# Another order of GpSimd's cuts, the query copies, one score chunk and the x statistics in a fused attention and expert kernel

**Profile.** One profiled execution on the slowest core, in us unless ns is written; L12 is line 12 of the kernel. 1 busy time (PEld: TensorE's weight loads), 2 busy tenths in 40 slices (PEclk: granted clock), 3 DMA queues, 4 the chain that ended last, 5 costly groups with the idle time before them and its releaser, 6 DMA issues.

```text
span 496.5 us, 19125 instructions
## 1 busy us (share of the span) xinstructions
PE 424.4 (85%) x7987; PEld 365.8 (74%) x7987; DVE 394.8 (80%) x979; ACT 290.8 (59%) x589; POOL 176.6 (36%) x314
## 2 busy tenths in 40 slices
PE   7888788988988888989888888998888889989755
PEld 3777576787867677787867678786867778788634
DVE  4888358978888897988888797988889797977676
ACT  7455566584748467484747567384847657364310
POOL 6557133333225243333325243333425241122220
PEclk9999989999999999999999999999999999999888
DMA  7201717354462625344372735345372715300000
GB/s 259 79 24 55 193 51 185 88 152 108 131 152 80 183 88 148 95 136 122 112 172 67 181 98 145 101 130 131 110 173 69 183 59 153 85 13 14 1 11 22
DMA packets 56949, 54.11 MB, mean 109 GB/s; under 512 B 7328, under 2 KB 47136, under 8 KB 56736
## 3 DMA queue, kind: packets, MB, share of 16 engines
q1 hardware_dynamic: 46784, 43.71, 32.2%
q10 hardware_dynamic: 10080, 9.18, 6.6%
HBM read 27.64 MB, written 21.10 MB: 98 GB/s over the span
## 4 chain that ended last, share of the span: by engine, by line
PE 49%; DVE 18%; issue 13%; ACT 10%; POOL 5%; DMA 2%; SPq 1%; DVEq 0%; POOLq 0%; ACTq 0%
DVE MXR L1655 6%; PE MX L507 6%; PE PO L642 5%; ACT PT L1052 5%; PE SC L507 5%; PE BC L642 5%; PE MX L514 4%; PE SC L514 4%; PE BA L493 2%; PE BA L494 2%; PE BA L495 2%; POOL RS L2006 2%; ACT QP L1092 2%; DVE XM L1803 2%; DVE HF L1602 1%
## 5 line engine op out<-in xcount | busy, mean ns | idle before, releaser
L1655 DVE TRANSPOSE_TENSOR_REDUCE MXR<-MX 128x16 f32<-128x512 f32 x256 | 178.4, 706 | 44.2 <-PE MX L514 40.2
L1052 ACT ACTIVATE PT<-SC 128x512 f32<-128x512 f32 x248 | 146.2, 612 | 38.2 <-PE SC L514 37.4
L507 PE MATMUL SC<-Z,K 128*128 128x128 f16 x992 | 96.9, 221 | 27.5 <-ACT PT L1052 25.0
L507 PE MATMUL MX<-Z,K 128*128 128x128 f16 x1056 | 102.7, 220 | 18.0 <-DVE MXR L1655 16.7
L507 PEld LDWEIGHTS SC<-Z,K 128*128 128x128 f16 x992 | 61.9, 98 | 35.2 <-ACT PT L1052 32.5
L507 PEld LDWEIGHTS MX<-Z,K 128*128 128x128 f16 x1056 | 65.5, 98 | 25.6 <-DVE MXR L1655 24.8
L514 PE MATMUL MX<-R,TZ 128*128 128x64 f16 x1456 | 72.9, 192 | 0.0
L514 PE MATMUL SC<-R,TZ 128*128 128x64 f16 x1360 | 68.2, 192 | 0.0
L514 PEld LDWEIGHTS MX<-R,TZ 128*128 128x128 f16 x1456 | 60.5, 97 | 0.0
L514 PEld LDWEIGHTS SC<-R,TZ 128*128 128x128 f16 x1360 | 56.6, 98 | 0.0
L1991 POOL TENSOR_SCALAR OC<-OC 128x256 f16<-128x256 f32 x15 | 6.1, 404 | 125.2 <-DVE OC L1638 125.2
(11 more groups left out here) (277 smaller groups left out, 951.5 us busy)
## 6 DMA issues: line engine op xcount, KB each, us to landing
turned_q<-QP SPq DMA_DIRECT2D x28, 512.0 KB, 3.0
R<-turned_q SPq DMA_DIRECT2D x56, 256.0 KB, 4.5
K<-wide_k ACTq DMA_DIRECT2D x14, 384.0 KB, 4.6
Z<-QD ACTq DMA_DIRECT2D x56, 64.0 KB, 3.4
wide_k<-QK SPq DMA_DIRECT2D x14, 192.0 KB, 2.0
XF<-in_x SPq DMA_DIRECT2D x16, 128.0 KB, 3.4
XB<-in_x SPq DMA_DIRECT2D x16, 128.0 KB, 2.7
out<-Y SPq DMA_DIRECT2D x15, 128.0 KB, 4.8
```

Of the source, the lines that this page charges most:

```text
L507: last = mm(bank[:, P * g:P * g + P], keys_of, Z[bt.par][:, :, g, QR * lb:QR * lb + QR], start=g == 0, stop=g == NG - 1 and not groups, sk ...
L1052: copy(PT[:, rt, :, QR * lb:QR * lb + QR], score_bank(bt, n)[:, :].rearrange("p (h l) -> p h l", h=NH), ACT.Exp, scale=SCALE).then_inc(s_e ...
L1655: v.tensor_reduce(MXR[:, rt, :].rearrange("p (j g b) -> p g j b", j=4, b=8)[:, :, :, lb], MX[n % 2][:, :].rearrange("p (h l) -> p h l", l= ...
```

**Timings so far.**

| | before |
|---|---|
| time, median of 3 runs (lowest, highest) | 497.68 us (497.26, 498.52) |
| the profiled execution's own time | 498.65 us |
| its span | 496.5 us |
| instructions | 19125 |
| PE busy | 424.4 us (85%) |
| DVE busy | 394.8 us (80%) |
| ACT busy | 290.8 us (59%) |
| POOL busy | 176.6 us (36%) |
| granted clock of PE, mean | 0.985 |

**Reference program.**

```python
def attn(x):                       # x: (16, 256, 128)
    q, k, v = proj(Wq, bq), proj(Wk, bk), proj(Wv, bv)        # 16 heads of 8
    a = einsum('bhld,bhrd->bhlr', q, k) * scale
    rel = einsum('bhld,lrd->bhlr', q, dist_emb[clip(r - l, -64, 8) + 64]) * scale
    return einsum('bhlr,bhrd->bhld', softmax(a + rel), v) -> (16, 256, 128) @ Wo.T + bo
def ffn(x):
    logits = x @ gate_w.T; sel = argmax(logits); rw = sigmoid(max(logits))
    for e in range(8):
        xs = x * (rw * (sel == e))[:, None]
        out += (xs @ w_up[e].T) * silu(xs @ w_gate[e].T) @ w_down[e].T
x = x + attn(layernorm(x))
x = x + ffn(layernorm(x))
```

**Patch.** The order of the work is changed on all five engines; no operation is added or taken away.

- SP: in the sequence of the first batches, the load of the maxima of x1 goes in front of the load of R of x2.
- PE: score chunk 0 stands in front of the second half of gate and up, score chunk 1 behind the first maximum chunk; both selections of the queries come later.
- ACT: the first exponential stands in front of the scaling of the gates; the copies of the queries (QP and QD) come two chunks later, the second norm one chunk later, the first norm three places sooner.
- DVE: the statistics of x (two operations each for statistics and aggregate) stand behind maxima 5 and 6 instead of 10 and 11.
- GpSimd: the hidden rows are cut in front of Q and K.

```diff
--- before.py
+++ after.py
@@ -462,8 +462,8 @@
             load_m(x0)
             write_keys(x2)
             write_queries(x2)
+            load_m(x1)
             load_r(x2)
-            load_m(x1)
             load_xf(Batch(0, 4))
             load_xb(x1)
             write_keys(x3)
@@ -850,27 +850,27 @@
                 values(i1)
                 gate_up(m2, 0)
                 project_qk(i2)
+                score_chunk(i0, 0)
                 gate_up(m2, 1)
                 max_chunk(i1, 0)
+                score_chunk(i0, 1)
                 max_chunk(i1, 1)
-                score_chunk(i0, 0)
-                score_chunk(i0, 1)
                 max_chunk(i1, 2)
                 project_out(m1)
                 score_chunk(i0, 2)
                 max_chunk(i1, 3)
-                queries(i2, 0)
                 score_chunk(i0, 3)
                 h_turn(m2)
                 max_chunk(i1, 4)
                 score_chunk(i0, 4)
+                queries(i2, 0)
                 max_chunk(i1, 5)
                 score_chunk(i0, 5)
                 max_chunk(i1, 6)
                 score_chunk(i0, 6)
-                queries(i2, 1)
                 max_chunk(i1, 7)
                 score_chunk(i0, 7)
+                queries(i2, 1)
                 max_chunk(i1, 8)
                 score_chunk(i0, 8)
                 down(m2)
@@ -1293,29 +1293,30 @@
                 turned_x1(i2)
                 values(i1)
                 qk(i2)
+                exps(i0, 0)
                 gates_scale(m2)
                 gate_tanh(m2)
-                exps(i0, 0)
                 exps(i0, 1)
                 exps(i0, 2)
-                queries(i2, 0)
                 exps(i0, 3)
-                queries_short(i2, 0)
                 turned_h(m2)
                 exps(i0, 4)
+                queries(i2, 0)
                 exps(i0, 5)
+                queries_short(i2, 0)
+                exps(i0, 6)
                 norm2(m1)
-                exps(i0, 6)
+                exps(i0, 7)
                 queries(i2, 1)
-                exps(i0, 7)
+                exps(i0, 8)
                 queries_short(i2, 1)
-                exps(i0, 8)
                 turned_x2(m1)
-                for n in range(9, 12):
-                    exps(i0, n)
+                exps(i0, 9)
+                norm1(i3)
+                exps(i0, 10)
+                exps(i0, 11)
                 weight_tanh(m1)
                 exps(i0, 12)
-                norm1(i3)
                 weight_sum(m1)
                 exps(i0, 13)
 
@@ -1829,16 +1830,16 @@
                 maxima(i1, 4)
                 ln2_aggregate(m1)
                 maxima(i1, 5)
+                ln1_stats(i3)
                 maxima(i1, 6)
                 hidden_mask(m2)
+                ln1_aggregate(i3)
                 maxima(i1, 7)
                 maxima(i1, 8)
                 maxima(i1, 9)
                 result(m2)
                 maxima(i1, 10)
-                ln1_stats(i3)
                 maxima(i1, 11)
-                ln1_aggregate(i3)
                 logits_max(m1)
                 maxima(i1, 12)
                 logits_less(m1)
@@ -2108,8 +2109,8 @@
             def step_all(trip, u):
                 i3, i2, i1, i0, m1, m2 = [Batch(trip, u + k) for k in (3, 2, 1, 0, -1, -2)]
                 attention(m1)
+                hidden(m2)
                 qk(i2)
-                hidden(m2)
                 rstd2(m1)
                 rows2(m1)
                 rstd1(i3)
```

**Estimate beforehand.** No engine is full (PE 24.73, DVE 23.62 of 28.20 us), so waits recurring each period set the time. Gains of 0.5 and 0.8 us make 1.3, times 13 is 17, less a little 16: 482 us, range 474 to 491.

**Outcome.** Change in run time: +0.83%.

The change made the kernel slower: 502.00 us (median of 4, 501.21 to 502.60) against 497.78 us (497.26 to 498.52), a ratio of 1.0083 with a 95% interval of 1.0060 to 1.0105. The profiled execution took 501.41 us, its span is 499.3 us.

The account below looks back on a forecast made before the run.

Parts of the forecast that it names:

- HF: On DVE, once a period: held up by GpSimd's QK remainder, should fall from 1.41 to about 0.3 us.
- the end of the period: ACT's 0.90 us wait for NM and PE's 1.01 us wait for the exponential nearly go: 0.8 us net.
- The sum of the two gains: Per loop period: HF's fall plus 0.8 us at the period's end; net of the chunk's give-back, 1.3 us.
- the moved score chunk: Ahead of gate and up's second half: gives back about half of HF's gain by one 0.6 us exponential; 0.5 us net.
- the later queries: Cost nothing by themselves, R being needed a third of a period after loading; ACT loss 0.1 us against 0.1 won.
- the new order of GpSimd: On GpSimd, hidden rows cut ahead of QK: named as what frees HF, with no cost given.
- a little for prologue and edge: Outside the loop: a small deduction taking the 17 us gain to 16 us.
- The strongest way to the other side: On ACT: QP and QD copies behind needed exponentials add 1.5 us wait per period, about 500 us; slower overall 0.06.

**Why the prediction was wrong.**

The main cause of the slowdown is score chunk 0 in front of the second half of gate and up. With this one move taken back, and all else of the change kept, the kernel took 479.22 us against 502.00 us for the whole change and 498.70 us for the kernel before. The chunk needs the row of maxima of its batch, which a transfer (Z<-M, four pieces) writes into Z, the tile that the score matmuls read. In the changed kernel it fell due 7.3 us after the joined maximum (the DVE operation MXC, once a batch) and the row landed after 7.6 us and more; PE waited 13.7 us for it in twelve periods of the loop. In the kernel before, the chunk stood 10.2 us after the joined maximum and waited for nothing.

The move is dear only together with the others. In the kernel before, the score chunks alone put forward cost 5.5 us (502.84 against 497.39 us). With the rest of the change and the old order of the first loads, chunk 0 in front cost 17.2 us (494.40 against 477.19 us), and with all of the change 22.8 us.

Point by point:

- The forecast said that HF, the product of the experts' hidden rows on DVE, is held up by GpSimd's second cut of Q and K (the QK remainder) and will fall to about 0.3 us. Right: 0.29 us instead of 1.41.
- It said that the end of the period gains 0.8 us by the sooner statistics and norm. Right, and slightly low: with these alone in the kernel before, the period fell by 1.04 us and the time to 487.32 us. (The norm went three exponentials forward, not two as the forecast had it.)
- The sum of the two gains, 1.8 us a period before any deduction, was about right: without the move of chunk 0 the period was 26.2 us instead of 28.17, that is 1.95 us less.
- It said that the moved score chunk gives about 0.5 us a period back, by one exponential in front of the gates. This is the step that failed. It priced the move on ACT alone and did not ask what the chunk itself waits for, the landing of Z<-M. The price was 1.9 us a period: 338.10 us for twelve periods against 315.69 us without it. Of this, 1.1 us a period was the wait for Z<-M. Put forward with chunk 1 in the kernel before, it cost 0.32 us a period, since there the row was mostly in time (1.9 us of waits in all); it cost that because GS, the product ahead of HF, was now held by the QK remainder, and HF had to run behind it.
- It said that the later queries cost nothing by themselves, as R (the queries laid out for the relative term) is needed long after its load. True of R, for which PE did not wait in the loop, and wrong for its neighbours. The load of R moves a megabyte (four times 256 KB) and now began 4.46 us before the load of the maxima instead of 5.46 (224.45 to 228.91, and 219.93 to 225.39). K (the keys) took 6.1 us to land instead of 4.6, Z<-QD (the queries' part of Z) 5.1 instead of 3.4 and Z<-M 4.7 instead of 3.2. With the queries, the second norm and GpSimd's order put back, and the chunk still in front, Z<-M landed in 3.5 us and the waits for it in the loop were 2.7 us. The Trainium skill, page "DMA: Bandwidth & Descriptors", section "Issuing engines are not separate DMA queues", says that transfers issued by different engines run on the same 16 DMA engines and interleave; the landing times of K, which ACT issues, beside a load that SP issues, agree. The later load of R is one half of it: the sooner statistics let the other loads start sooner. In one period of each kernel, the distance from the load of R to that of K was 4.99 us before, 4.16 with the statistics alone put forward and 3.58 with the whole change, and K landed in 4.6, 5.3 and 6.1 us (medians of the whole kernel). No run moved the load of R alone, so that it stretches the others is read from these rows and not shown by itself.
- It put the new order of GpSimd at no cost. The selection of the queries on PE now waits 0.5 us a period for the QK remainder (6.0 us in all, and 6.1 us in the kernel that took 479.22 us). What this wait is worth in time was not measured.
- It took off a little for prologue and edge. The order of the first loads was not priced. In the profiled executions R of x2 (batch 2) behind the maxima of x1 (batch 1) cost 2.2 us in the step from x1 to x2; with chunk 0 at its old place, the old order brought 479.22 down to 477.19 us.
- The strongest way to the other side was named as ACT: QP and QD copies in front of exponentials that PE needs, giving about 500 us. That did not happen; PE's waits for exponentials fell from 23.1 to 0.8 us. That its figure lies near the measured 502.00 us is luck.

The time lost had a part that no wait shows. Behind the two waits of 1.96 and 2.23 us the granted clock fell to 0.50, and PE's busy time in these two periods was together 3.1 us longer than in two others.

Left open: with only the order of the first loads put back, the changed kernel gained 7.6 us (494.40 us), of which that step explains 2.0. In its trace the loop was 3.07 us shorter, with 2.1 us less of waits for Z<-M and 1.4 us less of PE's busy time, and why the waits were shorter wasn't found.

**What to carry to other kernels.**

Before a consumer is moved forward, take the distance from the producer's end to the consumer, and compare it with the transfer between them, at the landing time that the new schedule will have and not the old. A change that shortens the period can bring the transfers nearer to the loads that stand before them (here 4.16 us from the load of R to that of K instead of 4.99, with the statistics alone put forward), so a transfer that had time to spare may have none after it. And when several moves are made at once, take out one at a time, and first the one that puts a consumer nearer to its producer: here it hid a gain of 4%.

**What was not expected of the hardware.**

The DVE operation that is held up while a GpSimd operation runs isn't always the same one. With the score chunks alone put forward in the kernel before, the gates came 0.35 us later; GS took 1.33 us and HF 0.29, where before it was 0.24 and 1.41. The sum of the two stayed at 1.6 us. The GpSimd operation ended 12.56 us after the joined maximum both times (at 236.08 and 266.16), but the second maximum started 0.31 us later, as HF was still to be run.

Of three waits of PE of about 2 us for Z<-M in the changed kernel, two (1.96 us, ending at 319.99, and 2.23 us, ending at 123.04) were followed by a fall of the granted clock to 0.50; behind the third (2.16 us, ending at 432.01) it stayed at 1.00, and so it did behind one of 1.63 us. The periods with the fall took 29.83 and 30.58 us, the other ten 27.02 to 28.37 us. In the changed kernel with the old order of the first loads it fell behind a wait of 2.24 us and not behind one of 2.01 us.
